# Folded query matrix made as (a1 by Wq) by the rotated keys, wo loaded first, LN statistics moved, in a gated cross-attention block

## The diff under test

G of a head is no longer Wq by t2. a1 is made with its ranks on the rows, transposed by a product with an identity matrix that is loaded, and multiplied by Wq into b (four slots, 64 ranks of two heads on the 128 rows, 512 columns). G is b by kr, with 64 rows in each product, so that two products sit on the two halves of the rows. Its bound uses the squares of b and the maximum of kr in place of wq and t2, and kr is multiplied by the scale of G before the G products. wo is loaded ahead of the keys; a1 comes after V slots 0 to 5, nine V slots come before b, five stand between the G slots and two behind them, whose low parts GpSimd makes. The loads of x start once b has used wq; the statistics of tiles 4 to 7 and their Newton steps move from the first period into the preparation; rows 4 to 7 come one period later. `weight_flag` moves ahead of the row sums of the last period.

```diff
+ROWS_OF_PERIOD = {0: (3,), 2: (4,), 3: (5,), 4: (6,), 5: (7, 8)}
+ROWS_OF_PERIOD.update({t: (t + LAG,) for t in range(6, NT - LAG)})
...
-        order = ["kr0", "kr1", "u0", "u1", "u2", "a1_0", "u3", "t2_0", "t2_1"]
-        order += [f"v{v}" for v in range(PAIRS - 1)] + ["a1_1", f"v{PAIRS - 1}", "t2_2", "t2_3"]
-        order += [f"v{v}" for v in range(PAIRS, 2 * PAIRS)] + [f"g{h}" for h in range(H)]
+        order = ["kr0", "kr1", "u0", "u1", "u2", "u3", "v0", "v1", "v2", "v3", "v4", "v5", "a1_0", "v6", "a1_1", "v7",
+                 "a1t0", "v8"] + [f"b{k}" for k in range(B_SLOTS)]
+        for n in range(H):
+            order += [f"g{n}"] + ([f"v{V_AFTER_G[n]}"] if n in V_AFTER_G else [])
+        order += [f"v{v}" for v in V_TAIL]
 
         def slot_of(stage, n):
             return slot(order.index(f"{stage}{n}"))
...
             return v_all[:, v // 2, s, v % 2 * 2:v % 2 * 2 + 2].rearrange("p b n -> p (b n)")
+
+        def g_part(s, n):
+
+            q, c = n // 2, n % 2 * 2
+            return g_all[:, s, c:c + 2, :, 2 * q * L:(2 * q + 2) * L].rearrange("p c b (h l) -> p h (c b) l", h=2)
+
+        def g_slot(n):
+            return slot_of("g", n).rearrange("p (h m l) -> p h m l", h=2, m=2 * B)
+
+        def v_tail_row(v):
+            return work[:, 2048 + v % 2 * HL:2048 + (v % 2 + 1) * HL]
...
-            load_keys(0)
-            load_keys(1)
             for g, (h0, h1) in enumerate(WO_PARTS):
                 sp.dma_start(wo[:, h0:h1], wo_d[:, h0:h1]).then_inc(wo_loaded[g], 16)
-            load_keys(2)
-            load_keys(3)
+            for g in range(4):
+                load_keys(g)
+            sp.dma_start(ident, ident_d).then_inc(ident_loaded, 16)
+            for g in range(4):
+                sp.dma_start(wq[:, 4 * g:4 * g + 4], wq_d[:, 4 * g:4 * g + 4]).then_inc(wq_loaded[g], 16)
...
-            load_batch(1)
-            transpose_rows(0)
-            transpose_rows(1)
-            load_batch(2)
-            load_batch(3)
+            for g in range(1, B):
+                load_batch(g)
+            for n in range(3):
+                transpose_rows(n)
+            sp.wait_ge(g_filled, H)
+            sp.wait_ge(v_tail_ready, len(V_TAIL))
             load_piece(0, wait=False)
             load_piece(1, wait=False)
-            transpose_rows(2)
             for t in range(NT):
                 if t == NT - 2:
 
...
-            copy_t2(2)
-            copy_t2(3)
-            for v in range(PAIRS, 2 * PAIRS):
-                first_part_of_v(v)
-                if v in (PAIRS + 1, PAIRS + 3):
-                    squares_of(wq, wq_loaded, WQ_PARTS, 2 + (v - PAIRS - 1) // 2)
+            copy_a1(0)
+            first_part_of_v(6)
+            copy_a1(1)
+            first_part_of_v(7)
+            act.wait_ge(a1t_filled, 1)
+            nc.scalar.activation(a1t.rearrange("p q r -> p (q r)"), slot_of("a1t", 0), ACT.Copy).then_inc(a1t_copied, 1)
+            first_part_of_v(8)
+            for k in range(B_SLOTS):
+                act.wait_ge(b_filled, k + 1)
+                b_rows = bt[:, 2 * k:2 * k + 2].rearrange("p q n -> p (q n)")
+                nc.scalar.activation(b_rows, slot_of("b", k), ACT.Copy).then_inc(b_copied, 1)
+                act.wait_ge(b_copied, k + 1)
+                act.wait_ge(squares_ready, squared[0])
+                nc.scalar.activation(junk[:, 0:2 * D], b_rows, ACT.Square,
+                                     accum_out=part_sum[:, squared[0]:squared[0] + 1]).then_inc(squares_ready, 1)
+                squared[0] += 1
             act.wait_ge(params_loaded, 80)
...
-                                     ACT.Copy, scale=s1("g_up")).then_inc(g_hi_ready, 1)
+                nc.scalar.activation(g_part(0, h), g_slot(h), ACT.Copy).then_inc(g_hi_ready, 1)
+                if h in V_AFTER_G:
+                    first_part_of_v(V_AFTER_G[h])
                 if h in (H - 6, H - 4, H - 2):
                     act.wait_ge(ln_ready, 1)
                     t = (h - H + 6) // 2
                     rows(t, t, t % 2, fresh=t < 2)
+            for v in V_TAIL:
+                first_part_of_v(v)
+                nc.scalar.activation(v_tail_row(v), slot_of("v", v), ACT.Copy, scale=s1("v_up")) \
+                    .then_inc(v_tail_scaled, 1)
 
...
-                nc.vector.tensor_copy(t2[:, k * 1024:(k + 1) * 1024], slot_of("t2_", k)).then_inc(t2_copied, 1)
             dve.wait_ge(max_shared, 1)
-            fold_bound(0)
+            fold_bound(0, DK)
             sum_of_parts(1, 0, len(WO_PARTS))
             dve.wait_ge(max_shared, 2)
             fold_scales(0, "v_up", v_scales_ready)
             step(nc.vector.tensor_scalar(s1("v_down"), s1("t1"), 1.0 / P_SCALE, None, ALU.mult))
-
...
-                    fold_bound(2)
-                    fold_scales(2, "g_up", g_scales_ready)
-                    nc.vector.tensor_scalar(s1("exp_scale"), s1("t1"), 1.0 / X_SCALE, None, ALU.mult) \
-                        .then_inc(exp_scale_ready, 1)
+            sum_of_parts(3, len(WO_PARTS), len(WO_PARTS) + B_SLOTS)
+            dve.wait_ge(max_shared, 3)
+            fold_bound(2, R)
+            fold_scales(2, "g_up", g_scales_ready)
+            for k in range(2):
+                kr_half = krt[:, 4 * k:4 * k + 4, :].rearrange("p q n -> p (q n)")
+                nc.vector.tensor_scalar(kr_half, kr_half, s1("g_up"), None, ALU.mult).then_inc(kr_scaled, 1)
+            nc.vector.tensor_scalar(s1("exp_scale"), s1("t1"), 1.0 / X_SCALE, None, ALU.mult) \
+                .then_inc(exp_scale_ready, 1)
...
-                    op0=ALU.mult, op1=ALU.subtract).then_inc(g_lo_ready, 1)
-                if 2 <= h < 2 + TPB:
-                    dve.wait_ge(first_x_loaded[h - 2], 16)
-                    x_statistics(h - 2)
+                nc.vector.tensor_tensor(g_part(1, h), g_slot(h), g_part(0, h), ALU.subtract).then_inc(g_lo_ready, 1)
+                if h in V_AFTER_G:
+                    second_part_of_v(V_AFTER_G[h])
+                if 3 <= h < 3 + TPB:
+                    dve.wait_ge(first_x_loaded[h - 3], 16)
+                    x_statistics(h - 3)
+            dve.wait_ge(x_loaded[1], 16)
+            for t in range(TPB, 2 * TPB):
...
             for i in range(NT):
                 attention_scores(i)
                 if i > LAG:
                     residual(i - LAG - 1)
                 attention_sums(i)
-                if i == 0:
-                    dve.wait_ge(x_loaded[1], 16)
-                elif i == 4:
+                if i == 4:
                     for g in range(2, B):
                         dve.wait_ge(x_loaded[g], 16)
...
                         nc.vector.tensor_tensor(out, in0, in1, ALU.subtract).then_inc(s2_begun, 1)
+                if i == NT - 1:
+                    weight_flag()
                 if i >= NT - TPB:
                     sums_of_duo_rows(i - (NT - TPB))
 
             residual(NT - 4)
-            weight_flag()
             residual(NT - 3)
             dve.wait_ge(maxima_copied, 1)
             step(nc.vector.tensor_scalar(w_big, maxima_ps[:, 0:3], EXACT / 4 - ZERO_POINT, None, ALU.is_gt))
...
             second_part_of_rows(2, 0)
+            for k, v in enumerate(V_TAIL):
+                pool.wait_ge(v_hi_ready, v + 1)
+                pool.wait_ge(v_tail_scaled, k + 1)
+                pool.wait_ge(v_filled, 2 * PAIRS)
+                nc.gpsimd.tensor_tensor(v_part(1, v), v_tail_row(v), v_part(0, v), ALU.subtract) \
+                    .then_inc(v_tail_ready, 1)
...
 
-            def make_t2(k):
-
+            def make_b(k):
+
+                pe.wait_ge(wq_loaded[k], 16)
                 for h in range(4 * k, 4 * k + 4):
                     half = (h % 2) * R
-                    at_h = (t2_at(h) % 4) * BL
-                    last = nc.tensor.matmul(slot_of("t2_", k)[:, at_h:at_h + BL], a1t[half:half + R, h // 2, :],
-                                            krt[half:half + R, h // 2, :], start=True, stop=True)
-                last.then_inc(t2_filled, 1)
+                    last = nc.tensor.matmul(slot_of("b", k)[half:half + R, h // 2 % 2 * D:(h // 2 % 2 + 1) * D],
+                                            a1t[:, h // 2, half:half + R], wq[:, h, :], start=True, stop=True)
+                last.then_inc(b_filled, 1)
+
+            def make_g(n):
+
+                q = n // 2
+                for c in range(2):
+                    for m in range(2):
+                        at_b, at_g = (n % 2 * 2 + c) * P, m * 512 + c * BL
+                        last = nc.tensor.matmul(slot_of("g", n)[:, at_g:at_g + BL],
+                                                bt[m * R:(m + 1) * R, q, at_b:at_b + P],
+                                                krt[m * R:(m + 1) * R, q, :], start=True, stop=True)
+                last.then_inc(g_filled, 1)
 
...
             pe.wait_ge(kr_copied, 2)
+            make_u(3)
+            for v in range(4):
+                pe.wait_ge(u_copied, v + 1)
+                make_v(v)
```

(201 more changed lines are left out.)

34 lines of the change are left out of this document (11 added, 23 removed).

## The computation

```python
# x (4, 512, 512), ctx (4, 64, 128); H = 16 heads, K = 128, D_C = 128, D_CQ = 384, R = 64
q_hk   = (LN(x) @ Wq.T).reshape(b, s, H, K)
q_big  = einsum('bshk,hkq->bshq', q_hk, w_kc_q)
q_r    = einsum('bshq,hqr->bhsr', q_big, W_qr)
k_r    = einsum('bld,hdr->bhlr', kv_rope, W_kr)          # kv_rope: rotated ctx
scores = einsum('bhsr,bhlr->bhsl', q_r, k_r)
attn   = softmax(scores)
ctx_c  = einsum('bhsl,bld->bhsd', attn, kv_rope)
out    = einsum('bhsd,hkd->bshk', ctx_c, w_kc_kv).reshape(b, s, H * K) @ Wo.T
x = x + tanh(g_xattn) * out
x = x + tanh(g_ffn) * FFN(LN(x))   # silu(gate) * up, then down; int32 weights, HID = 1408
```

## The kernel as it stood

| what | value |
|---|---|
| median of three runs | 481.93 us |
| profiled execution, its own time / span | 479.62 us / 477.8 us |
| TensorE busy | 460.6 us (96%) |
| VectorE / ScalarE / GpSimd busy | 331.4 us (69%) / 262.5 us (55%) / 254.0 us (53%) |
| mean granted TensorE clock | 0.992 |
| first 20 us: TensorE busy | 18.56 us |
| stretch 20 to 40 us: TensorE busy | 16.45 us, clock 1.00 then 0.83 |
| stretch 220 to 260 us: TensorE busy | 36.43 us, clock 0.96 |
| last square of wo ends / first scaled V copy starts | 28.31 us / 29.87 us |
| ScalarE drain of one slot | 1.11 us |
| ScalarE square of 1024 columns, with its accumulator read | 1.06 + 0.19 us |
| VectorE statistics of one tile of x | 0.67 + 0.18 us |
| VectorE finishes the last G slot | 92.39 us |
| VectorE computes the flag (four steps) | 249.44 to 251.18 us |

### One profiled run, no edit

The page is one execution under the profiler, slowest core; times in us unless marked ns, Lnnn a source line. Parts: engine busy times, 40 slices in busy tenths (PEclk is TensorE's granted clock), DMA queues, the critical chain, the costliest instruction groups (busy, mean ns, idle before and its releaser), DMA issues.

```text
span 477.8 us, 6437 instructions
## 1 busy us (share of the span) xinstructions
PE 460.6 (96%) x2202; PEld 224.2 (47%) x2202; DVE 331.4 (69%) x505; ACT 262.5 (55%) x351; POOL 254.0 (53%) x276
## 2 busy tenths in 40 slices
PE   8979999989999999999988999999999999999997
PEld 5725278634444444444433444444444444444444
DVE  1656699683698877888878677777534677776232
ACT  2575977634538456458563566666651666675000
POOL 0000003256776656887996389977453577776000
PEclk9999999999999999999998999999999999999999
DMA  8995032662668776467777000000577000000111
GB/s 272 419 373 218 0 91 88 207 161 51 133 148 166 181 210 132 110 170 167 147 152 137 3 0 1 1 1 1 121 161 181 23 1 1 1 1 1 66 44 67
DMA packets 89903, 52.65 MB, mean 110 GB/s; under 512 B 81552, under 2 KB 82064, under 8 KB 88464
## 3 DMA queue, kind: packets, MB, share of 16 engines
q1 hardware_dynamic: 89584, 52.10, 41.2%
q10 hardware_dynamic: 288, 0.16, 0.1%
HBM read 28.13 MB, written 4.19 MB: 68 GB/s over the span
## 4 chain that ended last, share of the span: by engine, by line
PE 77%; ACT 8%; DMA 5%; DVE 3%; POOL 3%; issue 2%; SPq 2%; ACTq 0%; DVEq 0%; POOLq 0%
PE psum L1608 28%; PE psum L1637 16%; PE psum L1588 14%; PE psum L1573 12%; PE psum L1535 4%; DMA v_region<-in_wo 4%; ACT g_region L842 2%; PE psum L1485 2%; ACT v_region L864 1%; ACT work L886 1%; ACT g_region L902 1%; DMA v_region<-x_rows 1%; ACT x_parts L897 1%; PE psum L1565 1%; PE psum L1461 1%
## 5 line engine op out<-in xcount | busy, mean ns | idle before, releaser
L1608 PE MATMUL psum<-v_region,g_region 128*128 128x512 f16 x544 | 123.3, 379 | 0.8 <-issue 0.8
L1588 PE MATMUL psum<-v_region,work 128*128 (+1 forms) x384 | 86.8, 384 | 3.6 <-DVE x_res L1251 3.6
L1608 PEld LDWEIGHTS psum<-v_region,g_region 128*128 128x128 f16 x544 | 53.1, 98 | 65.2 <-issue 1.3
L1573 PE MATMUL psum<-g_region,work 128*128 (+1 forms) x360 | 80.2, 379 | 2.7 <-DVE row_inv L1245 1.9
L1588 PEld LDWEIGHTS psum<-v_region,work 128*128 128x128 f16 x384 | 37.8, 99 | 50.4 <-issue 6.2
L1573 PEld LDWEIGHTS psum<-g_region,work 128*128 128x128 f16 x360 | 35.1, 98 | 45.9 <-issue 2.8
L1637 PE MATMUL psum<-g_region,v_region 128*128 128x512 f16 (+1 forms) x246 | 56.2, 360 | 0.0
L692 POOL TENSOR_TENSOR spare<-work,spare 128x1024 f16<-128x1024 f32 x16 | 34.1, 2132 | 16.2 <-ACT spare L916 16.1
L1404 DVE TENSOR_TENSOR psum<-psum,down_row 128x512 f32<-128x512 f32 x15 | 10.5, 699 | 39.5 <-PE psum L1637 39.5
L813 POOL TENSOR_TENSOR work<-work 128x512 f32<-128x512 f32 x22 | 28.0, 1274 | 15.0 <-ACT work L1014 15.0
L916 ACT ACTIVATE spare<-work 128x1024 f16<-128x1024 f32 x16 | 16.9, 1056 | 34.3 <-POOL work L698 31.0
(11 more groups left out here) (151 smaller groups left out, 781.2 us busy)
## 6 DMA issues: line engine op xcount, KB each, us to landing
work<-in_wffn SPq DMA_DIRECT2D x15, 512.0 KB, 4.5
x_res<-in_wq SPq DMA_DIRECT2D x4, 1024.0 KB, 16.5
out<-spare SPq DMA_DIRECT2D x15, 256.0 KB, 2.1
g_region<-in_wkcq SPq DMA_DIRECT2D x4, 768.0 KB, 15.6
v_region<-in_wo SPq DMA_DIRECT2D x3, 1024.0 KB, 14.5
x_res<-in_x SPq DMA_DIRECT2D x3, 1024.0 KB, 5.1
g_region<-in_wqr SPq DMA_DIRECT2D x4, 384.0 KB, 14.3
g_region<-in_wkckv SPq DMA_DIRECT2D x1, 1024.0 KB, 6.7
```

Source lines behind the costliest of these rows:

```text
L1573: last = nc.tensor.matmul(scores_ps(k)[:, n * 512:(n + 1) * 512], xt[:, m, sx, c, :], g_at(sy, c, b, n), start=c == 0 and sx + sy == 0, st ...
L1588: last = nc.tensor.matmul(out_ps(k), pt[:, m, sx, q, :], v_at(q, sy, b), start=q == 0 and sx + sy == 0, stop=q == PAIRS - 1 and sx == 1)
L1608: last = nc.tensor.matmul(ps, blocks(w, c), operand(o, sx, c), start=begin and c == 0 and (sx, w) == terms[0], stop=end and c == 1 and (sx ...
```

## A guess before measuring

The prediction took TensorE to bound the preparation and summed its terms as -6.7 + 1.5 + 6.5 + 3 - 2.7 - 1.5 = +0.1 us, no change: 482.0 us, range 477.0 to 487.0 us.

## On the chip

New time over old: 1.0118, so slower.

The changed kernel took 486.02 us (median of four runs, 485.59 to 486.95); the kernel before took 481.09 us beside it. The ratio is 1.0118, 95% interval 1.009 to 1.0147: slower by 1.2%, about 5 us.

A forecast was written before the change was run, and what follows sets the result against it.

The forecast's parts named there:

- The part up to the first tiles: Preparation through the first tiles: work saved and new waits together were to make the start 1.6 us slower.
- TensorE's work falls by 6.7 us: Preparation: removing t2 and the 128-row G saves 32.1 us; paired G, b and transposes of a1 cost 25.4 us.
- the rival of 492 us: G products on half the rows do not pair, keep 28 us behind the new wait; slower by over 0.5%: chance 0.26.
- V is released 3 us sooner, TensorE idles 1.5 us more: Ahead of V: wo first releases V about 3 us sooner, but TensorE has 4.8 us less to do before.
- 6.5 us of idling ahead of G: Before G: ScalarE's squares of all of b, the scale and the scaling of kr idle TensorE about 6.5 us.
- 3 us of idling while VectorE paces G: During G: VectorE's 21 drains and four statistics take 30 us against TensorE's about 26, costing 3 us beyond earlier idle.
- 2.7 us of idling behind the first scores goes: Two stretches behind the first scores: their 2.7 us of idle, mostly from Newton steps in that chain, disappears.
- 1.5 us won near 250 us: Near 250 us: TensorE's 3.57 us wait is for the flag; moving it 5 us earlier wins 1.5 us.

## Looking back

### Why the prediction of 482.0 us and "no change" came out 4 us too low

The measured 486.02 us lies inside the range of 477 to 487 us, but the change made the kernel slower by 1.2% where no change was forecast. The part up to the first tiles was to come out 1.6 us slower and came out 6.9 us slower (the attention of the second tile starts at 131.08 us instead of 124.15).

The main cause of the slower time is the new wait ahead of G. G's scale needs the squares of all of b, and b is finished only just before G. TensorE stood idle for 6.2 us there, from 54.07 to 60.29 us, and then worked at a lower clock. With the squares of b alone taken out, the kernel took 478.22 us, which is by the ratios 7.5 us less than the changed kernel, and 0.4% faster than the kernel before. In a second pair, where both kernels had the Newton steps of tiles 4 to 7 back in their old place, the squares cost 7.0 us by the ratios and 6.8 us in the traces, 5.05 us of waiting and 1.7 us of lower clock. This wait itself was forecast; what the forecast missed is that the gains set against it were not there, and that the clock falls behind it.

Step by step:

- **TensorE's work falls by 6.7 us.** The size of the products was right: a G slot went from 1.76 us to 1.0 us once the rows were halved, b took 7.0 us (7.6 forecast), the transposes 2.05 us (1.8). Products on 64 rows do run in pairs, so the rival of 492 us, in which they would keep the old price, did not come. The Trainium skill, TensorEngine Tiling (Array Packing), "Restrictions and Gotchas", says that different row tiles cannot access the same PSUM bank at the same time. Here the two halves write from columns 0 and 512 of a slot, and the trace shows that they overlap: 64 products of 256 columns in 18.3 us, 0.29 us each, against 0.44 us each before (28.1 us over 64); no run here puts both halves into one bank. But measured busy time for G, b and the transposes fell by only 4.8 us, and V's rose by 2.4 us, in part because some of both ran at the lower clock. By the start times, with the waits and the lower clock taken out, the work up to the second tile's attention fell by 5.9 us, 0.8 us less than forecast.
- **The clock.** The sum had no term for it. This is the step that failed most: about 3.7 us. Three stretches ran slow: two V slots at 28.97 us (5.71 us instead of about 3.7; the kernel before had its like there, three slots in 7.07 us instead of 5.37), the first G and V slots at 60.29 us (4.77 us instead of 3.07), and one tile's scores at 113.86 us (7.03 us instead of 5.34). The last two are new and cost 3.4 us. The last does not always come: with the flag put back in its old place and nothing else changed, the profile shows the same wait (2.72 us) and 5.34 us of scores behind it. A wait at the head of a long run of products is to be priced at its own length plus what the clock may take behind it: taking the squares out saved 5.1 us of waiting and 6.8 to 7.5 us of time. The Trainium skill, TensorE: Matmul & The Clock Gate, Part 1, says that the throttled state is the default and that activity releases it. The windows agree: the granted clock was 0.75 during the idling from 54 to 60 us, 0.68 from 60 to 66 us and 1.00 from 66 to 72 us.
- **V is released 3 us sooner, TensorE idles 1.5 us more.** The release was right: with the first keys loaded ahead of wo again, the fifth V slot started 3.1 us later and the kernel took 489.06 us, 3.0 us more by the ratios. That slot came 3.5 us sooner than in the kernel before. The wait itself is 4.9 us against 3.5 + 0.6 us before, so the idling grew by 0.8 us, half of what was booked.
- **6.5 us of idling ahead of G.** Measured 6.22 us: right in size and in cause. TensorE ended b at 54.07 us, ScalarE its squares 3.4 us later, and the scale and the scaling of kr took the other 2.8 us. ScalarE needed 2.1 us a slot, not the 2.4 us forecast, against TensorE's 1.8.
- **3 us of idling while VectorE paces G.** Measured 3.0 us (waits of 0.18, 0.86, 0.18 and 1.79 us), about 2 us more than the 1.0 us before. The longest of them, 1.79 us, was not VectorE's pace: VectorE waited for ScalarE, and ScalarE, with G slots behind it in its queue, had waited for the first Newton steps on GpSimd (ended at 86.6 us). VectorE itself was quicker than forecast, 2.35 us for two G drains and not 2.54.
- **2.7 us of idling behind the first scores goes.** It did not. TensorE still waited 2.75 us there (0.83 + 1.05 + 0.83 us before), and the clock fell behind it. The prediction counted what leaves GpSimd's queue (4.8 us of Newton steps) and not what enters it: the low parts of two V slots (4.2 us, from 97.60), and the same Newton steps still ahead of the first probabilities, at 101.90. That these low parts hold up the chain is read from the trace; no run took them away. Yet the move was good: with the Newton steps put back at the start of period 1 the kernel took 489.90 us: the fourth tile's wait shrank to 1.17 us, but the fifth tile's scores then waited 4.57 us for their rows. The forecast booked the idling as gone, where the move only kept it from growing.
- **1.5 us won near 250 us.** Right in mechanism: TensorE waited for the flag, though the profile named a residual. In place of 3.57 us of waiting there are 2.18 us for the last tile's probabilities and 1.23 us for the rows of the feed-forward; the gain is the lower clock that no longer follows. By the starts of the feed-forward the stretch won 1.5 us; timed, the flag moved alone made the kernel before 2.6 us faster (477.74 us), and putting it back in the changed kernel cost 2.8 us by the ratios (488.42 us). By the traces, with a lower clock early in the kernel before set aside, the flag is worth 2.0 us there and 2.15 us in the changed kernel. So 1.5 us was if anything too low.

Up to the second tile's attention the forecast was 5.3 us too low (6.9 against 1.6 us). The clock accounts for 3.7 us of that, the idling behind the first scores for 2.7 us and TensorE's work for 0.8 us; the three other waits came 2.0 us cheaper than booked. Behind it the two kernels drift apart by another 0.7 us before the flag gives back its 1.5 us. That the 482.0 us came as near as 4 us is partly luck: misses of 7.2 us one way met 2.0 us the other way, and the profiled executions are 6.0 us apart where the medians are 4.9.

### What to carry to other kernels

A bound or a scale that is taken from a product just made puts a serial chain (drain, square, reduce over partitions, fold) on the path, and the engine that was busy all along stands still for the whole of it; here the squares alone were 5.1 us of the 6.2 us of standing and cost 6.8 to 7.5 us with the clock, more than the 5.9 us of work that the cheaper product saved. Take the scale from something known earlier, or put independent products (here the five V slots that stand between the G slots) into that gap; neither was built in a form that could be kept, as the kernel without the squares had a scale with no tie to b. When a wait names a tile, check that the tile's last write really comes just before the start: a register that is loaded has no record of its own in these profiles, and the start followed the flag, not the residual. When a profile is compared with another, look first whether the clock fell behind the same waits in both.

### What was not expected of the hardware

- Waits of nearly the same length ahead of the same products were followed by a lower clock in one kernel and not in another: 2.75 us ahead of the fourth tile's scores, then 7.03 us for 24 products, in the changed kernel; 2.72 us, then 5.34 us, both in the one without the squares of b and in the one with only the flag put back, whose preparation is the same as in the changed kernel. At the last tile's attention a wait of 2.63 us was followed by 7.04 us for 24 products (without the squares, Newton steps put back); ahead of the fifth V slot the kernel before waited 3.55 us and its three slots took 7.07 us, and with the flag alone moved the wait was 3.04 us and they took 5.37 us.
- From the end of the write of the flag on VectorE to the first product behind the register's load went 1.03 us in the kernel before (251.18 to 252.21), and 1.09 us in the changed kernel with the flag put back (258.85 to 259.94).
